# A three-layer graph convolution inside a larger kernel: the identity added to loaded diagonal blocks, inverse roots of degrees on all partitions, round counts in registers

**Profile.** How to read it: one execution, slowest core, us unless ns; L and a number is a source line. 1 busy time by engine, 2 the same in 40 slices (tenths; PEclk the granted TensorE clock), 3 DMA queues, 4 the chain that set the end, 5 groups by cost and what they waited for, 6 DMA issues and landing times. The chain is left out here.

```text
span 2416.6 us, 36771 instructions
## 1 busy us (share of the span) xinstructions
PE 2063.5 (85%) x12595; PEld 1673.2 (69%) x12596; DVE 1585.8 (66%) x3700; ACT 1164.8 (48%) x3031; POOL 770.7 (32%) x848
## 2 busy tenths in 40 slices
PE   5999999899999998887877777777777777776799
PEld 4999999754546457886766767776766667664445
DVE  5999999700000005998688989898989898973200
ACT  4999999600000005884454545554545454543400
POOL 3000000000000000000477777777777777750000
PEclk7999999999999998998999989899999998987799
DMA  4456555797887955552445454545454545440586
GB/s 109 106 162 174 147 137 141 222 324 243 315 278 263 317 185 96 116 117 42 147 140 166 139 167 140 166 139 167 139 167 140 166 141 165 143 127 28 191 300 199
DMA packets 450144, 409.11 MB, mean 169 GB/s; under 512 B 185866, under 2 KB 359796, under 8 KB 449946
## 3 DMA queue, kind: packets, MB, share of 16 engines
q1 hardware_dynamic: 406132, 298.75, 41.2%
q0 software_dynamic: 38656, 106.27, 14.6%
q10 hardware_dynamic: 5158, 1.61, 0.3%
HBM read 275.48 MB, written 110.58 MB: 160 GB/s over the span
## 5 line engine op out<-in xcount | busy, mean ns | idle before, releaser
L1647 POOL DMA_INDIRECT l_kv_rows<-rows_kv,src_i x784 | 742.8, 947 | 265.7 <-issue 217.2
L1848 PE MATMUL psum<-w_onehot,w_lo_weighted 128*128 128x225 f32 (+4 forms) x1960 | 368.2, 338 | 30.2 <-DVE w_onehot L1742 29.9
L1848 PEld LDWEIGHTS psum<-w_onehot,w_lo_weighted 128*128 128x128 f32 x1960 | 343.3, 205 | 55.2 <-DVE w_onehot L1742 48.1
L748 PE MATMUL psum<-w_onehot,w_lo_weighted 128*128 128x225 f32 (+4 forms) x1960 | 340.8, 320 | 4.6 <-DVE w_onehot L721 4.6
L1094 PE MATMUL psum<-l_dense_in,l_h_rows 128*128 128x512 f32 (+2 forms) x870 | 340.8, 538 | 0.0
L1742 DVE TENSOR_SCALAR w_onehot<-psum,blk_key 128x225 f32<-128x225 f32 (+4 forms) x980 | 337.7, 386 | 0.0
L748 PEld LDWEIGHTS psum<-w_onehot,w_lo_weighted 128*128 128x128 f32 x1960 | 320.3, 191 | 8.2 <-DVE w_onehot L721 4.7
L1683 ACT ACTIVATE w_lo_weighted<-w_lo,blk_w 128x128 f32<-128x128 bf16 x980 | 307.4, 392 | 0.0
L1832 PE MATMUL psum<-l_messages_exps,l_onehot 128*64 128x136 f32 x1568 | 208.7, 287 | 114.5 <-DVE l_messages_exps L1799 114.3
L1138 DVE TENSOR_TENSOR l_layer_out<-psum,dinv_bcast 128x512 f32<-128x512 f32 (+2 forms) x21 | 13.1, 624 | 413.9 <-PE psum L1094 391.2
L1832 PEld LDWEIGHTS psum<-l_messages_exps,l_onehot 128*64 128x64 f32 x1568 | 183.8, 140 | 129.1 <-DVE l_messages_exps L1799 127.3
(11 more groups left out here) (287 smaller groups left out, 2729.7 us busy)
## 6 DMA issues: line engine op xcount, KB each, us to landing
l_dense_in<-dense_w SPq DMA_DIRECT2D x87, 1280.0 KB, 6.6
dense_w<-w_columns SPq DMA_DIRECT2D x25, 1600.0 KB, 8.6
dense_w<-w_columns SPq DMA_DIRECT2D x12, 3200.0 KB, 12.6
counts<-w_count_columns SPq DMA_DIRECT2D x25, 800.0 KB, 5.2
l_dense_in<-dense_w SPq DMA_DIRECT2D x18, 960.0 KB, 5.0
l_dense_in_early<-dense_w SPq DMA_DIRECT2D x13, 1280.0 KB, 6.6
l_kv_rows<-rows_kv,src_i POOLq DMA_INDIRECT x784
l_dense_in<-dense_w SPq DMA_DIRECT2D x17, 452.5 KB, 3.4
```

Of the source, the lines that this page charges most:

```text
L748: last = nc.tensor.matmul(A_PS[p % 2][:, j % 2, a:a + n], LW[:, k, t, :], OH[:, k, o:o + n], start=(t == 0), stop=(t == TB - 1), skip_grou ...
L1647: pool.indirect_dma_start(out=KV[:, k, t, :], out_offset=None, in_=t_kv, in_offset=bass.IndirectOffsetOnAxis(ap=srcI[:, g, t:t + 1], axis= ...
L1848: last = nc.tensor.matmul(B_PS[j % 2][:, a:a + n], BLW[:, j % SL, t, :], BOH[:, j % SL, o:o + n], start=(t == 0), stop=(t == TB - 1), skip ...
```

**Starting point.**

| | before |
|---|---|
| time, median of 2 (us) | 2419.65 (2418.92 to 2420.38) |
| profiled execution: its time / its span (us) | 2418.34 / 2416.6 |
| TensorE matmul busy, whole span | 2063.5 us (85%) |
| VectorE, ScalarE, GpSimd busy, whole span | 66%, 48%, 32% |
| layer stage: first matmul to last (us from the span's start) | 475.8 to 905 |
| GpSimd busy between 476 and 890 us | 0.0 us |

**Computes.**

```python
loops = jnp.arange(num_nodes)
row = jnp.concatenate([edge_index[0], loops])
col = jnp.concatenate([edge_index[1], loops])
w = jnp.concatenate([edge_weight, jnp.ones((num_nodes,))])
deg = jax.ops.segment_sum(w, col, num_segments=num_nodes)
dinv = jnp.where(deg > 0, jax.lax.rsqrt(deg), 0.0)
norm = dinv[row] * w * dinv[col]

def _gcn_conv(x, W, b):
    h = x @ W
    return jax.ops.segment_sum(norm[:, None] * h[row], col, num_segments=n) + b

h = relu(_gcn_conv(h, W0, b0)); h = relu(_gcn_conv(h, W1, b1)); x = x + _gcn_conv(h, W2, b2)
```

**Change tried.** Three things are changed. GpSimd adds the identity to the diagonal block of each part of the matrix after it has landed, in place in the ring's buffer, and TensorE waits for this (`l_own`) before the part's first block; the product with the identity stays only in the first chunk of the first layer. `DINV` is turned into inverse roots where it stands, on all partitions, by VectorE (compare, bound, reciprocal, multiply) and ScalarE (square root), chunk by chunk; `spread` and the copies are gone from this stage. The two counts are loaded into registers once, at the end of each engine's program of the stage that builds `A_w`, and the later stages use these registers. `T1` is allocated earlier, and GpSimd's program of the general path ends with a wait. In the diff, the same line `hold_counts(...)` is also added for TensorE, ScalarE and GpSimd.

```diff
@@ -157,11 +158,17 @@
         big_ps = ctx.enter_context(nc.psum_tensor("psum", [P, 8, 512], F32))
         ps = [big_ps[:, i, :] for i in range(8)]
 
+        held = {}
+
+        def hold_counts(eng):
+            held[eng.engine] = (eng.value_load(rounds_i[0:1, 0:1], min_val=1, max_val=MAX_ROUNDS),
+                                eng.value_load(rounds_i[0:1, 2:3], min_val=1, max_val=MAX_ROUNDS + 1))
+
         def reg_rounds(eng):
-            return eng.value_load(rounds_i[0:1, 0:1], min_val=1, max_val=MAX_ROUNDS)
+            return held[eng.engine][0]
 
         def reg_general(eng):
-            return eng.value_load(rounds_i[0:1, 2:3], min_val=1, max_val=MAX_ROUNDS + 1)
+            return held[eng.engine][1]
 
         def chunk(t, c):
             return t[:, c * CH:(c + 1) * CH]
@@ -725,6 +732,7 @@
                             dve.wait_ge(d_set, 1)
                             dve.wait_ge(s_none, 16)
                             fr_dve(dve)
+                        hold_counts(dve)
 
                     @block.tensor
                     def _(pe):
...
@@ -826,6 +837,7 @@
                                 load_part(sp, 0).then_inc(r_ld[0], 16)
                         if counting:
                             store_counts(NB - 1)
+                        hold_counts(sp)
                         sp.wait_ge(s_st[0], 16 * ((len(spans) + 1) // 2))
                         sp.wait_ge(s_st[1], 16 * (len(spans) // 2))
                 retire()
@@ -888,6 +900,7 @@
                 with pool.If(R > 1):
                     nc.gpsimd.memset(GW[:], 0.0).then_inc(g_clr, 1)
                     nc.gpsimd.memset(GN[:], 0.0).then_inc(g_clr, 1)
+                    pool.wait_ge(over, 1)
 
             def sp_part(sp):
                 R = reg_general(sp)
@@ -1023,6 +1036,7 @@
         with stage():
             HT = H0T
             relc = sb("dst_rel_round_l0", [P, NG, TILES])
+            T1 = sb("l0_layer_out", [P, 2, CW])
             RGB = sb("l0_dense_in", [P, RING - EARLY, HS, CW])
             def load_first(sp, again=None):
@@ -1037,15 +1051,31 @@
 
             g_pool, g_sp, g_act, g_dve, g_pe = general("gen_w", A_w, False, True, load_first, first_loaded)
             live.extend(r_ld)
-            T1 = sb("l0_layer_out", [P, 2, CW])
-            sp_pe, sp_act = (sem(f"deg_{s}") for s in ("spread", "copied"))
+            dg_set, dg_root, dg_inv = (sem(f"deg_{s}") for s in ("bounded", "root", "inverse"))
             r_used, l_ev, l_h, l_hr, l_hc = (
                 sem(f"l0_{s}") for s in ("part_used", "scaled", "h_ready", "rows_made", "rows_copied"))
             NCH = len(CHUNKS)
+            l_own = sem("l0_own_added")
+
+            def own_blocks(u):
+
+                c0, w, k = parts[u % len(parts)]
+                return [h for h in range(HS * k, HS * k + HS) if c0 <= h * P < c0 + w] if u >= NSL else []
+
+            own_upto = list(accumulate(len(own_blocks(u)) for u in range(3 * len(parts))))
+
             with nc.Block() as block:
                 @block.gpsimd
                 def _(pool):
                     g_pool(pool)
+                    for u in range(3 * len(parts)):
+                        c0, w, k = parts[u % len(parts)]
+                        for h in own_blocks(u):
+                            if h == own_blocks(u)[0]:
+                                pool.wait_ge(r_ld[u % RING], 16 * (u // RING) + 16)
+                            o, n = h * P - c0, min(P, c0 + w - h * P)
+                            at = slot(u)[:, h % HS, o:o + n]
+                            nc.gpsimd.tensor_tensor(at, at, ident[:, 0:n], ALU.add).then_inc(l_own, 1)
 
                 @block.sync
                 def _(sp):
@@ -1064,8 +1094,6 @@
                         pe.wait_ge(l_h, i + 1)
                         if i >= 4:
                             pe.wait_ge(l_hc, i - 3)
-                        if i == 0:
-                            pe.wait_ge(sp_act, NCH)
                         for j in range(w // P):
                             last = nc.tensor.matmul(ps[4 + i % 4][:, j * P:(j + 1) * P], HT[:, c0 + j * P:c0 + (j + 1) * P], wW[l], start=True, stop=True)
                         last.then_inc(l_hr, 1)
@@ -1080,17 +1108,13 @@
                             for h in range(NB):
                                 if c == 0 and l and h == 20:
                                     rows(l, NCH - 1)
-                                if i == 0 and h == 20:
-
-                                    for k in range(NCH):
-                                        if k >= 4:
-                                            pe.wait_ge(sp_act, k - 3)
-                                        spread(ps[4 + k % 4], DC, k).then_inc(sp_pe, 1)
                                 if c == 0 and l and h in CHUNK_OF:
                                     pe.wait_ge(l_hc, (l - 1) * NCH + CHUNK_OF[h] + 1)
                                 if h % HS == 0:
                                     pe.wait_ge(r_ld[u % RING], 16 * (u // RING) + 16)
-                                own = c0 <= h * P < c0 + w
+                                    if own_blocks(u):
+                                        pe.wait_ge(l_own, own_upto[u])
+                                own = i == 0 and c0 <= h * P < c0 + w
                                 last = nc.tensor.matmul(ps[i % 4][:, 0:w], HR[:, l % 2, h, :], slot(u)[:, h % HS, 0:w],
                                                         start=(h == 0), stop=(h == NB - 1 and not own), skip_group_check=True)
                                 if own:
@@ -1118,8 +1142,8 @@
 
                     g_act(act)
                     for c, (c0, w) in enumerate(CHUNKS):
-                        act.wait_ge(sp_pe, c + 1)
-                        nc.scalar.copy(DINV[:, c0:c0 + w], ps[4 + c % 4][:, 0:w]).then_inc(sp_act, 1)
+                        act.wait_ge(dg_set, 2 * c + 2)
+                        nc.scalar.activation(DINV[:, c0:c0 + w], DINV[:, c0:c0 + w], ACT.Sqrt).then_inc(dg_root, 1)
                     for l in range(1, 3):
                         for c in range(NCH):
                             rows(l, c)
@@ -1127,7 +1151,23 @@
                 @block.vector
                 def _(dve):
                     g_dve(dve)
-                    dve.wait_ge(sp_act, NCH)
+
+                    def bound(c):
+                        c0, w = CHUNKS[c]
+                        V.tensor_scalar(T1[:, c % 2, 0:w], DINV[:, c0:c0 + w], 0.0, None, ALU.is_gt).then_inc(dg_set, 1)
+                        V.tensor_scalar(DINV[:, c0:c0 + w], DINV[:, c0:c0 + w], 1e-30, None, ALU.max).then_inc(dg_set, 1)
+
+                    bound(0)
+                    bound(1)
+                    for c, (c0, w) in enumerate(CHUNKS):
+                        dve.wait_ge(dg_root, c + 1)
+                        V.reciprocal(DINV[:, c0:c0 + w], DINV[:, c0:c0 + w]).then_inc(dg_inv, 1)
+                        dve.wait_ge(dg_inv, 2 * c + 1)
+                        V.tensor_tensor(DINV[:, c0:c0 + w], DINV[:, c0:c0 + w], T1[:, c % 2, 0:w], ALU.mult).then_inc(dg_inv, 1)
+                        if c + 2 < NCH:
+                            dve.wait_ge(dg_inv, 2 * c + 2)
+                            bound(c + 2)
+                    dve.wait_ge(dg_inv, 2 * NCH)
                     for l in range(3):
                         bias = vec[:, B0 + l:B0 + l + 1]
                         for c, (c0, w) in enumerate(STREAM):
```

More of the change, by code:

```diff
@@ L1 @@
 import math
+from itertools import accumulate
 from contextlib import ExitStack, contextmanager
@@ L759, in _ @@
                             fr_rows(pe)
+                        hold_counts(pe)
                     @block.scalar
@@ L791, in _ @@
                             fr_act(act)
+                        hold_counts(act)
                     @block.gpsimd
@@ L804, in _ @@
                             nc.gpsimd.memset(CS[:, 0, :, used:8 * BLK], 0.0).then_inc(s_zero, 1)
+                        hold_counts(pool)
                     @block.sync
```

**Predicted.** The prediction took TensorE, busy without a gap, to set the layer stage's time. Savings of 15 + 5.7 + 7, some 28 us, gave 2392 us, with a range of 2379 to 2408 us.

**Effect.** Run time went down by 1.1%.

| | before | changed |
|---|---|---|
| time, median (us) | 2419.65 (2418.92 to 2420.38, 2 runs) | 2393.82 (2391.65 to 2395.98, 2 runs) |
| ratio of the times | | 0.9893, 95% interval 0.9851 to 0.9936 |
| once more, on one chip (us) | 2418.18 (10 runs) | 2392.69 (4 runs) |
| ratio of these | | 0.9895, 95% interval 0.9871 to 0.9918 |
| span of the profiled execution (us) | 2416.6 | 2389.9 |

The kernel became 1.1% faster, some 26 us. Single executions of one kernel differ by up to 12.6 us (the kernel before took 2411.3 to 2423.9 us over all its executions), so terms of a few us are better read inside the traces than from the times.

What follows compares the result with a forecast made beforehand.

Steps and rivals of the forecast that it cites:

- products taken off TensorE: Layer stage: 71 of the 75 products with the identity go, 0.21 us each, saving 15 us.
- the spreading: First chunk of the layer stage: spreading the roots holds TensorE for 5.7 us, and all of it goes.
- loads taken off four stage borders: Starts of four stages: loading the counts early saves 1.5 to 2 us at each border, 7 us together.
- The two large terms: Layer stage: 15 us from 71 products with the identity removed and 5.7 us from the spreading of the roots removed.
- Transfers: Layer stage: DMA room is left, since transfers move 292 GB/s but reached 385 GB/s when the ring was refilled.
- GpSimd hidden: Layer stage: additions on idle GpSimd cause no counted wait, though up to 2 us may show at a layer's start.
- the rival by which the additions are exposed: Layer stage: GpSimd's 71 additions end too late, at an assumed 0.5 us each cost 35 us, time about 2427 us.
- The chain on VectorE: Layer stage: the new VectorE and ScalarE chain runs beside the first chunks; four PSUM banks give slack, counted as nothing.

**Why the prediction came out right, and which term did not.**

**What it said.** 2392 us, 28 us less: 15 us from products taken off TensorE, 5.7 us from the spreading taken off TensorE, and 7 us from loads taken off four stage borders. Measured were 2393.8 and 2392.7 us. The two large terms were right; the third was several times larger than what the traces show, and that the total still came out within 2 us is partly luck.

**The main cause.** The kernel became faster because work was taken off TensorE in a stage where it is never idle. The layer stage, from its first matmul to the next stage's first, fell from 431.55 us to 409.5 us, 22 of the 26 us. It splits into two independent parts: with only the additions moved to GpSimd it took 415.8 us (15.7 us less), with only the roots computed by VectorE and ScalarE 426.0 us (5.6 us less). The remaining 0.7 us is the clock, which rose earlier in the first five blocks of this trace (7.23 us instead of 7.93 us); behind these blocks the stage gave 21.4 us, in both traces of the changed kernel, and the parts alone gave 15.8 and 5.6 us.

**The products with the identity.** The prediction took 0.21 us each from the trace, and 0.22 us each were saved. The small difference comes from its price of a block alone, 8.75/20 us for each of two records: these 8.75 us include the end of the last record, and from start to start the 20 records took 8.59 us (502.18 to 510.77 us). This fits the Trainium skill: the page "FP8 and Floating Point Precision", section "TensorE Precision Notes", says that true FP32 takes four passes through the array, and "TensorE: Matmul & The Clock Gate", section "Wait — 56ns, not 53.3ns?", gives 55.6 ns from start to start for 128 columns at 2.4 GHz; an estimate from these pages is 4 x 55.6 = 222 ns. The trace agrees, with 15.7 us / 71 = 221 ns, a mean in which three products have only 53 columns.

**Transfers.** The prediction said that the transfers had room, since the ring of buffers had been refilled at 385 GB/s where the steady part took 292 GB/s. It held: in the changed kernel TensorE stays without a gap, and 371 GB/s were seen in the stretch that had shown 385 GB/s.

**GpSimd hidden.** The prediction said that the additions would be hidden, with up to 2 us showing at a layer's start. Nothing showed: the additions that were closest ended 1.35 us before TensorE needed them. With GpSimd's work tripled the waits came just there, twice 2.3 us, and nowhere else. So the rival by which the additions are exposed, 35 us, was wrong, though the margin at a layer's start is only about three additions of 0.45 us.

**The chain on VectorE.** Its seven reciprocals, 3.35 us for 128x512, make a chain of 30 us (476.77 to 507.00 us), longer than the first chunk. TensorE went on to the second chunk at 498.50 us, and the first chunk was read only 8.5 us later, at 507.04 us (in the kernel before 0.3 us later, 506.48 to 506.75 us). It cost nothing, as the prediction said: TensorE had three more banks to go on with and shows no gap.

**The term that was mis-sized: the counts.** The prediction gave the early loading 7 us, 1.5 to 2 us at each of four guarded borders (the starts of the stages where each engine loaded a count), by comparing an idle time of 9.7 us before a guarded stage with 5.5 us for two borders without a load. That inference failed: with the loads gone from the stage's start, TensorE's idle time before the layer stage is 9.4 us, 0.3 us less. The border ahead of the sums fell from 8.1 to 7.7 us and the last one from 12.9 to 12.3 us. The third rose from 9.3 to 10.6 us, but it also fell to 5.7 us in a kernel whose loads were unchanged, so it says nothing of loads. The other three together were 30.5 to 30.9 us in three kernels with the loads and 29.1 to 29.4 us in four kernels with the counts held in registers: 1.1 to 1.8 us for three loads, 0.4 to 0.6 us each, where 1.75 us was assumed. The kernel that only held the counts was 2.4 to 8.2 us faster by its times, an interval that 7 us fits in; it is the idle time at its borders, 2.2 us less with the third one counted, that speaks against 7 us. With three more loads at each border these three borders grew by 5.9 us, 0.65 us a load, and the kernel by 10.6 us (6.3 to 14.8), 0.9 us a load. So a load has a price of about half a microsecond at a border, by the times perhaps up to 1.2 us, and most of the 9.7 us is not the load. What it is (barrier, clearing of semaphores, the guard's branch, the next program's first instructions) was not taken apart.

**What stays open.** The times say 25.5 us, the layer stage accounts for 22 and the loads for one or two. The other 2 us or so can't be placed: in eight traces the first matmul of the last part of the building stage begins anywhere from 458.2 to 462.6 us, in code that no kernel had changed up to there, and the interval of the whole, 19.8 to 31.2 us, holds 22 us too. The cause of the third border's spread, 5.7 to 10.6 us with one load or none, is open as well. With 15.8, 5.6 and 1.4 us in its three terms the prediction would have said 2397 us. That it said 2392 us and came within 2 us is luck: a term too large by about 5 us met a layer stage that gave 1.3 us more than its terms and a spread of the size of the rest.

**What to carry to other kernels.**

When one engine is busy without a gap in a stage, a small instruction repeated there is worth the time from its start to the next start, not its recorded duration (0.22 us against the 0.38 us of its two records here), and it can be moved to an idle engine as long as that engine gets its input early: measure the distance at the tightest place, here where a layer of short chunks hands over to wide ones, not the average one. Before an idle time at a stage border is put down to one instruction in it, multiply that instruction and see what the border does; at three borders, nine loads more added 5.9 us and the removal of the three there took 1.1 to 1.8 us. And compare a border in several kernels that share it before it counts as evidence: a fourth one here moved by 3.6 us with no change to it. Where executions of a kernel differ by ten us, compare the stage that was changed, trace against trace: 431.55, 431.0 and 431.5 us in three kernels that share this stage, against 409.5 and 409.9 us. Leave out its start where the clock is still rising, and the agreement is 423.61 to 423.63 us against 402.26 to 402.27 us.

**What the runs showed of the hardware.**

A gap of 2.3 us in TensorE's work, forced twice when GpSimd's work was tripled, was followed by two different things. After the first, 10 records of 512 columns took 4.53 us, as at the full clock. After the second, 20 took 10.52 us instead of 8.75 us, and the granted clock over 740 to 770 us was 0.94, so part of it ran at 1.2 GHz, the lower of the two levels.

VectorE and GpSimd slowed each other in the few places where they met. The timeline of the changed kernel in the third convolution:

```profile
858.53 1.73 POOL L1078 TENSOR_TENSOR l_dense_in<-l_dense_in,ident 128x128 f32<-128x128 f32 x3 [22.82 <-DMA l_dense_in<-dense_w]
858.59 0.94 DVE L1183 SCALAR_TENSOR_TENSOR xT<-l_layer_out,vec,xT 128x512 f32<-128x512 f32 x1
```

Three additions took 1.73 us instead of 1.28 us, and the VectorE operation with two inputs in SBUF 0.94 us instead of 0.75 us. The Trainium skill, page "SBUF — State Buffer", section "🔬 SBUF: two separate sides", says that a VectorE operation with two SBUF inputs and a GpSimd operation that reads SBUF take a shared pair of ports in turn, each for a whole instruction. The trace agrees in that both became longer. A VectorE operation with one SBUF input (L1181) also grew beside three additions, from 0.49 to 0.68 us, at 587.94 us. All this cost nothing here, since TensorE waited for none of these operations.
